# When weights are rounded and subtracted beside the second attention of a decoder layer

### What does this kernel compute?

```python
x = _layernorm(x + _L0_attn_ref(x, W_qk, W_v, alibi_slope))
x = _layernorm(x + _L0_xattn_ref(ctx, ctx, x, Wk, Wv, bv, Wq, bq, Wo, bo))
# _L0_ffn_ref:
gate_logits = jnp.einsum('bsd,ed->bse', x, gate_w) + gate_b + expert_bias
top_idx = jnp.argmax(gate_logits, axis=-1)
for e in range(NUM_EXPERTS):
    mask = (top_idx == e)[..., None].astype(x.dtype)
    h = jax.nn.relu(jnp.einsum('bsd,df->bsf', x, w1[e]) + b1[e])
    y = jnp.einsum('bsf,fd->bsd', h, w2[e]) + b2[e]
    out = out + mask * y
x = _layernorm(x + out)
```

### What was edited?

The subtractions are done in whole quarters (1024 columns) instead of halves. The roundings and subtractions are placed anew in the stages: part of the roundings stand behind the copies of rT and of ccT on ScalarE, part of the subtractions between `copy_cT` and the second LayerNorm's `ln_apply` on VectorE. On TensorE the gate product of an earlier row stands behind the score product. On GpSimd the bias addition of the next row waits for the score product and has three buffers instead of two.

```diff
-        x1b = [sb(f"x1b{u}", [S, D]) for u in range(2)]
+        x1b = [sb(f"x1b{u}", [S, D]) for u in range(3)]
...
-        LOW_FIRST = [0, 0, 2, 2, 2, 3, 3, 3, 3]
-        LOW_SECOND = [4] * B + [6, 2]
-        HIGH_FIRST = [0, 1, 1, 1, 2, 1, 2, 2, 2]
-        HIGH_SECOND = [2] * B + [4]
+        HIGH_FIRST = [0, 1, 1, 1, 1, 1, 1, 1, 2]
+        HIGH_SECOND = [3, 2, 3, 2, 2, 2, 2, 2, 4]
+        LOW_FIRST = [0, 0, 1, 1, 1, 1, 1, 2, 1]
+        LOW_EARLY = [0, 2, 1, 1, 0, 0, 2, 1, 1]
+        LOW_LATE = [4, 0, 2, 1, 2, 2, 0, 1, 0, 2]
...
             def add_bias(k):
 
                 pool.wait_ge(s["x1_ready"], k + 1)
-                if k >= 2:
-                    pool.wait_ge(s["y2_ready"], k - 1)
+                if k >= 3:
+                    pool.wait_ge(s["y2_ready"], k - 2)
...
+            add_bias(0)
             for n in range(B + 1):
-                if n < B:
-                    add_bias(n)
+                if n + 1 < B:
+                    pool.wait_ge(s["sc2_psum"], n + 1)
+                    add_bias(n + 1)
                 if n >= 1:
                     rstd(2, n - 1, S)
...
                     if i >= AHEAD:
-                        act.wait_ge(s["lo_ready"], 2 * (i - AHEAD) + 1)
+                        act.wait_ge(s["lo_ready"], i - AHEAD + 1)
...
                         act.activation(rT[:, d, :], cols2(0)[:, d, :], ACT.Identity, bias=c_x[:, d:d + 1]).then_inc(s["rT_ready"], 1)
+                    split_hi(1)
                 if n >= 1:
                     act.wait_ge(s["ccT_psum"], n)
                     copy(ccT[:, :, :], cols2(4)).then_inc(s["ccT_ready"], 1)
-                split_hi(HIGH_SECOND[n] // 2)
+                split_hi(1 if n < B else 2)
...
-                split_hi(HIGH_SECOND[n] - HIGH_SECOND[n] // 2)
+                split_hi(HIGH_SECOND[n] - 2)
...
-                    dve.tensor_tensor(low(i // 4, i % 4, h * HALF, HALF), raw(i, h * HALF, HALF),
-                                      high(i // 4, i % 4, h * HALF, HALF), ALU.subtract).then_inc(s["lo_ready"], 1)
+                        dve.wait_ge(s["lo_ready"], i - AHEAD + 1)
+                    dve.tensor_tensor(low(i // 4, i % 4, 0, QW), raw(i, 0, QW),
+                                      high(i // 4, i % 4, 0, QW), ALU.subtract).then_inc(s["lo_ready"], 1)
...
                 if n == B:
-                    split_lo(LOW_SECOND[n])
+                    split_lo(LOW_EARLY[n])
...
                 if n + 1 < B:
                     copy_cT(n + 1)
+                if n < B:
+                    split_lo(LOW_EARLY[n])
                 if n >= 1:
...
                     ln_apply(2, x2[(n - 1) % 2][:, :], y2[:, :], S, n - 1).then_inc(s["x2_ready"], 1)
-                if n < B:
-                    split_lo(LOW_SECOND[n])
-            split_lo(LOW_SECOND[B + 1])
+                split_lo(LOW_LATE[n])
+            split_lo(LOW_LATE[B + 1])
...
-                if n >= 3:
-                    gate(n - 3)
                 if n < B:
                     pe.wait_ge(s["x1T_ready"], n + 1)
                     project(cols2(0), a_x, x1T).then_inc(s["rT_psum"], 1)
...
                     last.then_inc(s["sc2_psum"], 1)
+                if n >= 3:
+                    gate(n - 3)
```

More of the change, by code:

```diff
@@ L229, in waited @@
             e.sem_inc(s["passed"], 1)
-        HALF = QW // 2
-        PIECES = 2 * 4 * E
+        QUARTERS = 4 * E
         def high(e, q, at, n):
@@ L329, in add_bias @@
                 pool.wait_ge(s["x1_ready"], k + 1)
-                if k >= 2:
-                    pool.wait_ge(s["y2_ready"], k - 1)
+                if k >= 3:
+                    pool.wait_ge(s["y2_ready"], k - 2)
                 if k == 0:
                     pool.wait_ge(s["bx_ready"], 1)
-                pool.tensor_tensor(x1b[k % 2][:, :], x_all[:, k, :], b_x[:, :], ALU.add).then_inc(s["x1b_ready"], 1)
+                pool.tensor_tensor(x1b[k % 3][:, :], x_all[:, k, :], b_x[:, :], ALU.add).then_inc(s["x1b_ready"], 1)
             def load(name, dst, src):
@@ L436, in copy @@
                 return act.activation(dst, src, ACT.Copy, scale=scale)
-            quarters = iter(range(4 * E))
+            quarters = iter(range(QUARTERS))
             def split_hi(count):
@@ L544, in _ @@
                     copy_x2T(n - 2)
-                split_hi(HIGH_SECOND[n] - HIGH_SECOND[n] // 2)
+                split_hi(HIGH_SECOND[n] - 2)
             copy_x2T(B - 1)
-            split_hi(4 * E)
+            split_hi(QUARTERS)
             def rows_hi(n, u):
@@ L630, in ln_apply @@
                                          ALU.subtract, ALU.mult)
-            pieces = iter(range(PIECES))
+            quarters = iter(range(QUARTERS))
             def split_lo(count):
                 for _ in range(count):
-                    i = next(pieces, None)
+                    i = next(quarters, None)
                     if i is None:
                         return
-                    i, h = i // 2, i % 2
                     dve.wait_ge(s["hi_ready"], i + 1)
@@ L643, in split_lo @@
                     if i >= AHEAD:
-                        dve.wait_ge(s["lo_ready"], 2 * (i - AHEAD) + 2)
-                    dve.tensor_tensor(low(i // 4, i % 4, h * HALF, HALF), raw(i, h * HALF, HALF),
-                                      high(i // 4, i % 4, h * HALF, HALF), ALU.subtract).then_inc(s["lo_ready"], 1)
+                        dve.wait_ge(s["lo_ready"], i - AHEAD + 1)
+                    dve.tensor_tensor(low(i // 4, i % 4, 0, QW), raw(i, 0, QW),
+                                      high(i // 4, i % 4, 0, QW), ALU.subtract).then_inc(s["lo_ready"], 1)
             def prepare(n):
@@ L705, in _ @@
                     dve.wait_ge(s["x1b_ready"], n)
-                    dve.scalar_tensor_tensor(y2[:, :], bank[5][0:S, 0:D], st[0:S, 5:6], x1b[(n - 1) % 2][:, :],
+                    dve.scalar_tensor_tensor(y2[:, :], bank[5][0:S, 0:D], st[0:S, 5:6], x1b[(n - 1) % 3][:, :],
                                              ALU.mult, ALU.add).then_inc(s["y2_ready"], 1)
@@ L819, in _ @@
             need(do(dve.tensor_tensor(row_out[:, :], bank[7][:, 0:COLS], unused, ALU.add)))
-            split_lo(PIECES)
+            split_lo(QUARTERS)
             dve.sem_inc(s["y3_ready"], 2)
@@ L1107, in _ @@
             pe.wait_ge(s["b2_in"], 16)
-            pe.wait_ge(s["hi_ready"], 4 * E)
-            pe.wait_ge(s["lo_ready"], PIECES)
+            pe.wait_ge(s["hi_ready"], QUARTERS)
+            pe.wait_ge(s["lo_ready"], QUARTERS)
             used = pe.value_load(slots_used[0:1, 0:1], min_val=TILES, max_val=SLOTS)
```

### Where does the old version spend its time?

One profiled execution on the slowest core, in us unless ns is written; L12 is line 12 of the kernel. 1 busy time (PEld: TensorE's weight loads), 2 busy tenths in 40 slices (PEclk: granted clock), 3 DMA queues, 4 the chain that ended last, 5 costly groups with the idle time before them and its releaser, 6 DMA issues.

```text
span 240.0 us, 4338 instructions
## 1 busy us (share of the span) xinstructions
PE 188.8 (79%) x1158; PEld 147.0 (61%) x1169; DVE 137.0 (57%) x397; ACT 112.9 (47%) x284; POOL 70.3 (29%) x125
## 2 busy tenths in 40 slices
PE   7998998749496969779684627689999999999900
PEld 7787777538475666557564427247777766666700
DVE  0248568793817354472728579154666667777740
ACT  2465756945535434544532700155555555566400
POOL 3741234250202022020200104301355455545541
PEclk9999799997859788797887555799999999999975
DMA  5999985970353552625240000101001111111100
GB/s 154 301 328 366 215 167 203 364 270 19 101 194 81 197 177 84 196 87 171 53 141 19 4 20 22 32 12 25 22 25 28 44 32 44 30 39 30 22 26 12
DMA packets 17005, 26.13 MB, mean 109 GB/s; under 512 B 1738, under 2 KB 13284, under 8 KB 16992
## 3 DMA queue, kind: packets, MB, share of 16 engines
q1 hardware_dynamic: 14848, 22.74, 31.5%
q0 software_dynamic: 1472, 2.71, 4.1%
q10 hardware_dynamic: 672, 0.52, 0.7%
HBM read 24.12 MB, written 2.37 MB: 110 GB/s over the span
## 4 chain that ended last, share of the span: by engine, by line
PE 49%; DVE 14%; SPq 9%; DMA 8%; issue 7%; ACT 6%; POOL 4%; DVEq 1%; POOLq 0%; ACTq 0%
PE bank L889 20%; DMA w_all<-in_L_ffn_w 8%; PE bank L1116 6%; DVE w_all L645 4%; PE bank L1117 4%; ACT w_all L436 4%; PE bank L1125 3%; PE bank L1138 3%; PE bank L1136 3%; PE bank L1137 3%; PE bank L1118 3%; SPq L267 3%; SPq L278 3%; POOL st L325 2%; DVE st L617 2%
## 5 line engine op out<-in xcount | busy, mean ns | idle before, releaser
L436 ACT ACTIVATE work<-bank 128x224 f32<-128x224 f32 (+3 forms) x66 | 30.0, 456 | 38.2 <-PE bank L901 16.1
L645 DVE TENSOR_TENSOR w_all<-w_all 128x512 bf16<-128x512 f32 x64 | 41.7, 709 | 0.0
L436 ACT ACTIVATE w_all<-w_all 128x1024 f16<-128x1024 f32 x32 | 33.0, 1048 | 16.1 <-DVE w_all L645 16.1
L323 POOL TENSOR_TENSOR st<-st 112x1 f32<-112x1 f32 (+1 forms) x27 | 7.1, 263 | 111.7 <-DVE st L624 111.7
L571 ACT ACTIVATE work<-bank,b1T 128x128 f32<-128x128 f32 x88 | 26.3, 372 | 18.0 <-PE bank L1125 18.0
L889 PE MATMUL bank<-pcT,work 125*128 125x112 f32 x96 | 21.0, 402 | 15.4 <-ACT pcT L436 15.4
L889 PEld LDWEIGHTS bank<-pcT,work 125*128 125x128 f32 x96 | 19.2, 302 | 16.6 <-ACT pcT L436 16.6
L836 DVE CAST work<-work 128x256 f16<-128x256 f32 x44 | 13.5, 306 | 21.8 <-ACT work L571 21.8
L889 PE MATMUL bank<-work 128*112 128x112 f32 (+2 forms) x72 | 20.9, 422 | 4.6 <-DVE work L796 3.5
L1136 PE MATMUL bank<-w_all,work 128*128 x88 | 24.0, 273 | 0.3 <-DVE work L838 0.2
L1138 PE MATMUL bank<-w_all,work 128*128 x88 | 24.0, 273 | 0.0
(11 more groups left out here) (168 smaller groups left out, 345.7 us busy)
## 6 DMA issues: line engine op xcount, KB each, us to landing
w_all<-in_L_ffn_w SPq DMA_DIRECT2D x32, 512.0 KB, 9.6
work<-in_ctx SPq DMA_DIRECT2D x8, 375.0 KB
x_rows<-x SPq DMA_DIRECT2D x8, 112.0 KB, 1.9
work<-in_x SPq DMA_DIRECT2D x1, 448.0 KB, 9.6
work<-in_x SPq DMA_DIRECT2D x1, 336.0 KB, 5.2
wqk_s<-in_L_attn_W_qk ACTq DMA_DIRECT2D x1, 256.0 KB, 3.7
w_all<-in_L_xattn_Wq SPq DMA_DIRECT2D x1, 256.0 KB, 5.7
w_all<-in_L_attn_W_v ACTq DMA_DIRECT2D x1, 256.0 KB, 6.2
```

The source lines that it names most:

```text
L436: return act.activation(dst, src, ACT.Copy, scale=scale)
L645: dve.tensor_tensor(low(i // 4, i % 4, h * HALF, HALF), raw(i, h * HALF, HALF), high(i // 4, i % 4, h * HALF, HALF), ALU.subtract).then_in ...
```

### How long did it take before?

| | before |
|---|---|
| time, median of 3 runs | 242.87 us (241.22 to 244.84) |
| the profiled execution, time | 241.77 us |
| its span | 240.0 us |
| PE busy | 188.8 us (79%) |
| DVE busy | 137.0 us (57%) |
| ACT busy | 112.9 us (47%) |
| POOL busy | 70.3 us (29%) |
| L436, roundings, x32 | 33.0 us, mean 1048 ns |
| L645, half subtractions, x64 | 41.7 us, mean 709 ns |
| L889, context product with pcT, x96 | 21.0 us, 15.4 us idle before it |
| mean granted clock of TensorE | 0.868 |

### What was expected?

The prediction took a loop of waits through DVE, ACT and PE to bound the kernel from 60 to 130 us. Its terms, 14 + 1.3 + 1 - 0.3 = 16 us saved, gave 227 us, range 221 to 235.

### Did it help?

Run time went down by 13.3%.

The changed kernel takes 210.84 us (median of 4 runs, 210.05 to 213.78) where the kernel before takes 242.75 us beside it (4 runs). Executions of one kernel differ by a per cent or two with the mean clock that they were granted (213.78 us at 0.917, 210.05 us at 0.939), and the medians in this document are over all of them. The ratio is 0.867, with a 95% interval of 0.858 to 0.876.

A forecast was written before the change was run, and what follows sets the result against it.

The forecast's parts named there:

- the loop: Second attention: DVE's subtraction, ACT's rounding and its copy of pcT hold up PE's products; the change cuts this chain of waits.
- the idle time gained: PE's waits for pcT (15.4 us) and x2T (2.5 us) come off the path; about 14 of 17.9 us is kept.
- the length of a stage without idle time: Stage of the second attention: PE's own work then sets it, at near 8.3 us instead of 10.5.
- Small terms: Outside the stages: about 1.3 us saved between the attentions, about 1 us after routing, 0.3 us lost ahead of the gate's result.
- the turn between the attentions: One quarter stands ahead of the last LayerNorm where three halves took 2.65 us: about 1.3 us saved.
- After routing: Two whole quarters are left where six halves were: about 1 us saved, unless the gather then ends last.
- The 0.3 us that were to be lost: Ahead of the gate's result: some 0.3 us more, set against the savings.
- The rival: Whole-quarter subtractions and GpSimd's rstd slow each other, DVE becomes the wait: about 240 us; within 2% 0.09, slower 0.03.

### Why was the prediction right in direction and half the size?

**The main cause.** In the kernel before, a rounding on ScalarE waited for a subtraction on VectorE that stood behind the second LayerNorm, and the copy of pcT stood behind that rounding; TensorE idled 1.76 us for it in a regular stage, and behind that it ran for 3.4 us at 0.50 to 0.65 of its clock. The roundings had run so far ahead of the subtractions (12 against 9 quarters at the start of the second attention) that the next one needed the subtraction of its own stage. The change deals them out anew (9 against 8 quarters), and no rounding waits for a subtraction any more. With this part alone the kernel before took 213.4 us against 243.0, that is 29.5 of the 32 us; its second attention went from 82.2 to 58.5 us, against 54.0 in the changed kernel. Moving the rounding that still stood ahead of pcT and moving the gate product bring the rest, and they count only together: a regular stage takes 6.86 us without either, 6.85 or 7.25 us with one of them, and 6.31 us with both.

**Right: the loop.** The prediction said that VectorE's subtraction, ScalarE's rounding and the copy of pcT bound the stage, and that the change cuts this loop. ScalarE's wait for the subtraction went from 16.1 us to none, TensorE's for pcT from 15.4 to 1.4 us.

**Right: the idle time gained.** The prediction kept 14 us of 17.9. In the second attention TensorE's idle time fell by 14.5 us (19.9 to 5.4).

**Wrong: the length of a stage without idle time.** The step that failed reads "PE's own work then sets the stage, at near 8.3 us instead of 10.5". The 8.3 us is TensorE's busy time in a stage of the kernel before, 8.26 us. But in that stage it ran at 0.50 to 0.65 of its clock for 3.4 us (98.03 to 101.40), after it had stood idle, so that the number held a cost of the very wait that the change takes away. The same work at a clock of 1.00 takes 6.31 us. The term left out is 1.95 us per stage and 13.7 us over the second attention (busy 62.31 us before, 48.63 after). The prediction held the clock of the kernel before as given.

That the clock follows from the idle time, two runs show from both sides. With 14 useless transposes in place of the waiting, the kernel before went from 10.5 to 8.86 us a stage at a clock of 1.00, though ScalarE waited for the subtraction just as long (16.1 us in all). The weights' DMA is not what slows the products: in that run the score products took 1.26 us with 385 GB/s beside them, and 1.91 us with 130 GB/s in the kernel before. With 1.93 us of idle time put back, a regular stage of the changed kernel went from 6.31 to 9.96 us, 1.93 of it idle and 1.71 slower products. What the runs leave open is which idle time brings the clock down: one stage of that same run kept a clock of 1.00 behind 1.93 us. The page "TensorE: Matmul & The Clock Gate" of the Trainium skill, section "Part 1: The HAM clock gate", says that the throttled state is the default and that activity releases it; the traces agree, with 0.50 and 1.00 granted and the clock at 0.50 behind 1.76 us of idle time.

**Small terms.** At the turn between the attentions the prediction had 1.3 us, for one quarter of subtraction ahead of the last LayerNorm instead of three halves. The quarter did take 1.21 us where the halves took 3.64. But from the last sum of the first attention to the first row maximum of the second it is 5.32 us instead of 5.52, so the turn gained 0.2 us. Behind the quarter VectorE waited 0.44 us for GpSimd, and the normalising step then took 2.11 us instead of 0.40, with two bias additions of GpSimd (0.71 us each) beside it:

```profile
47.22 1.21 DVE L647 TENSOR_TENSOR w_all<-w_all 128x1024 bf16<-128x1024 f32 x1
48.87 2.11 DVE L632 TENSOR_SCALAR work<-y,st 112x256 f32<-112x256 f32 x1 [0.44 <-POOL st L325]
```

The first attention, with the turn, became 1.5 us shorter and the experts 1.8 us, which the prediction had not. Both go with a stretch at a clock of 0.50 in the kernel before (26.7 to 30.0 and 153.0 to 156.4 us). With the gate product alone put back, the changed kernel has the same code in these two parts and yet took 44.2 and 87.5 us for them, as the kernel before (44.4 and 87.6). So of these 3.3 us only the turn's 0.2 are shown to come from the change; what sets such a stretch is open. After routing 1 us was forecast "unless the gather then ends last": it does end last, at 120.75 us, and the whole stretch gained 0.3 us. The 0.3 us that were to be lost between the last sum and the logits of the gate were 0.1 us.

**The rival.** The prediction's way to no gain was that whole-quarter subtractions beside GpSimd's rstd (its part of the LayerNorm) slow both until VectorE sets the stage. The slower rstd is seen: at 60.55 and 66.06 us a subtraction starts together with the second operation of rstd, and that takes 1.64 and 1.62 us instead of 0.55; at 93.84 us, where the subtraction starts 0.2 us later, it takes 0.55. The page "SBUF — State Buffer" of the Trainium skill, section "SBUF: two separate sides", says that a VectorE operation with two SBUF inputs and a GpSimd operation that reads SBUF exclude each other from a shared pair of ports; these durations agree with it. The subtractions were not slowed (1.22 us each), and whole quarters cost VectorE less than halves, 38.1 against 41.7 us in all. In the second attention TensorE waited for none of this: LayerNorm's result is wanted only a stage later, and VectorE is busy for 4.80 of 6.31 us. With halves instead of quarters the time was the same, 210.3 us.

### What carries over to other kernels?

A busy time of TensorE read from a stage with gaps in it is not the work of that stage: look at the granted clock of the stretch just behind each gap, and count the products at the duration that they have where the clock is 1.00. When a change closes the gaps, its worth is the idle time plus what those gaps took from the clock. In engines that work in program order, a side task with a dependency of its own should stand where its wait is already satisfied. Where two tasks share a few buffers, the first of them must not run ahead to the last free one, or each of its pieces waits for the newest piece of the other. After that the place of a piece was worth half a microsecond to one in a stage here, and its size nothing.

### What did the runs show that was not expected?

- Idle time on TensorE had no single price. Regular stages with 0.90 us of it kept a clock of 1.00 and cost 0.94 us (7.25 against 6.31); regular stages with 1.93 us cost 3.65 us. Its length alone does not decide: behind one wait of 1.93 us in that same run, behind 1.59 us in the run with the useless transposes, and behind 2.08 us for a load of the context in the run with the gate product put back, the clock stayed at 1.00, while behind 1.76 us it fell in every regular stage of the kernel before. What else decides, the runs do not show.
- Useless work made a kernel faster: 14 transposes per stage in place of waiting brought 242 us to 231 us. It has its price where there is nothing to wait for. The first context product of that kernel began at 59.34 us, against 55.84 us in the kernel before.
- Delays do not add up. A rounding ahead of pcT makes a regular stage 0.94 us longer and the gate product in its old place 0.54 us, each put back singly in the changed kernel; with both, a stage is 0.55 us longer, since one runs in the other's shadow. In the whole kernel they cost 6.9 and 3.8 us singly and 2.6 us together (213.44 against 210.84, with halves and the old bias addition in as well).
